# A new order of the first tile's steps on TensorE, ScalarE and VectorE, with the first diagonals made one at a time between steps of a recurrence

### What does this kernel compute?

```python
def gnn(seq, graph, e_weight, Wx, Wh, b):          # seq = layernorm(x)
    beta = seq @ e_weight / rowsum(graph)
    agg = einsum('blu,blm->bmu', beta, graph)
    h = 0
    for t in range(256):                           # one after the other
        h = tanh(agg[:, t] @ Wx + h @ Wh + b)
x = x + gnn(layernorm(x), adj, ...)
# ffn on layernorm(x), in 2 chunks of 128 positions per sequence:
scores, ind = top16 of pairs of (top16, top16) per position and head   # "route"
k = einsum('bnhk,bnhkd->bnhd', softmax(scores), keys_table[ind])
v = einsum('bnhk,bnhkd->bnhd', softmax(scores), values_table[ind])
x = x + causal_attention(q, k, v) @ Wo
```

### Which lines change?

The three lists of `FIRST_STEPS` are put in another order, and `diagonals` gets an argument: in the first tile, for heads 0 and 2, it runs one step of the recurrence behind each diagonal. Every step is still done once, and the 88 steps of the recurrence that lie in this tile stay 88.

```diff
 FIRST_STEPS = (
-    "r24 v7 s7 k0.0 a7 k0.1 o7 k0.2 k0.3 s0 r24 v1 a0 o0 s1 k2.0 a1 k2.1 o1 k2.2 k2.3 s2 y a2 o2 l q0 q1 "
-    "f0 q2 q3 f1 v3 s3 k4.0 a3 k4.1 o3 f2 k4.2 k4.3 s4 f3 a4 o4 v5 s5 k6.0 a5 k6.1 o5 k6.2 k6.3 d0 d1",
-    "D0.0 D0.1 D0.2 D0.3 r24 v7 x7 p7 r6 a7 r6 o7 r6 r6 v0 x0 p0 D2.0 D2.1 D2.2 D2.3 r24 v1 a0 o0 x1 p1 "
-    "r6 a1 r6 o1 r6 r6 v2 x2 p2 y n a2 o2 l q0 q1 f0 q2 q3 f1 D4.0 D4.1 D4.2 D4.3 v3 x3 p3 a3 o3 f2 v4 x4 "
-    "p4 f3 D6.0 D6.1 D6.2 D6.3 a4 o4 v5 x5 p5 a5 o5 w d0 d1 d2",
-    "k7.0 k7.1 k7.2 k7.3 r7 i7 r0 i0 k1.0 k1.1 k1.2 k1.3 r1 i1 r2 y i2 n o k3.0 S0 k3.1 S1 k3.2 k3.3 r3 "
-    "i3 S2 r4 i4 S3 C k5.0 k5.1 k5.2 k5.3 F0 r5 i5 F1 W R0 R3 d0 d1",
+    "r24 v7 s7 k0.0 k0.1 a7 k0.2 o7 k0.3 s0 r12 a0 r6 o0 r6 v1 s1 k2.0 k2.1 a1 k2.2 o1 k2.3 y s2 l q0 q1 f0 "
+    "f1 f2 f3 q2 q3 a2 o2 v3 s3 k4.0 k4.1 k4.2 k4.3 a3 o3 s4 a4 o4 v5 s5 k6.0 a5 k6.1 o5 k6.2 k6.3 d0 d1",
+    "D0.0 D0.1 D0.2 D0.3 r8 v7 r6 x7 r6 p7 a7 r6 o7 r6 v0 D2.0 x0 D2.1 p0 D2.2 a0 D2.3 r2 o0 r6 v1 r6 x1 r6 "
+    "p1 a1 r6 o1 r6 v2 y x2 n p2 l q0 q1 f0 D4.0 f1 D4.1 f2 D4.2 f3 D4.3 q2 q3 a2 o2 v3 x3 p3 v4 a3 o3 D6.0 "
+    "D6.1 D6.2 D6.3 x4 p4 w a4 o4 v5 x5 p5 a5 o5 d0 d1 d2",
+    "k7.0 k7.1 k7.2 k7.3 r7 i7 r0 i0 k1.0 k1.1 k1.2 k1.3 k3.0 k3.1 r1 i1 k3.2 k3.3 y r2 n i2 o S0 S1 r3 S2 i3 "
+    "S3 C r4 F0 i4 F1 W R0 k5.0 k5.1 k5.2 k5.3 r5 i5 R3 d0 d1",
 )
@@
-            def diagonals(n, c, h, k):
+            def diagonals(n, c, h, k, steps=0):
@@
                 for s in range(k * ROWS, k * ROWS + ROWS):
                     last = nc.scalar.activation(diag[:, s, :], ident[:, :], ACT.Copy, scale=w[:, c, h, s:s + 1])
+                    if s % ROWS < ROWS - 1:
+                        recur(min(steps, 1))
                 last.then_inc(diag_ready, 1)
+                recur(min(steps, 1))
@@
-                        diagonals(n, c, number(step), chunk_of(step))
+                        diagonals(n, c, number(step), chunk_of(step), 1 if first and number(step) < 4 else 0)
```

### What did one profiled run look like?

The page is one execution under the profiler, slowest core; times in us unless marked ns, Lnnn a source line. Parts: engine busy times, 40 slices in busy tenths (PEclk is TensorE's granted clock), DMA queues, the critical chain, the costliest instruction groups (busy, mean ns, idle before and its releaser), DMA issues.

```text
span 9479.9 us, 195566 instructions
## 1 busy us (share of the span) xinstructions
PE 8121.4 (86%) x50335; PEld 7137.7 (75%) x50335; DVE 7273.3 (77%) x30090; ACT 6114.9 (65%) x18725; POOL 6809.7 (72%) x7198
## 2 busy tenths in 40 slices
PE   6678888888888888888888888888888888888888
PEld 4577777777777777777777777777777777777777
DVE  2478778778778778778778778778778778778776
ACT  3356666666666666666666666666666666666665
POOL 0577777777777777777777777777777777777776
PEclk7689999999999999999999999999999999999999
DMA  2266667666666666666666667666666666667666
GB/s 64 81 196 224 227 215 232 223 219 226 230 214 229 227 220 222 225 216 229 224 219 227 223 219 230 228 214 229 225 219 228 224 217 228 225 218 230 225 219 206
DMA packets 668602, 2036.55 MB, mean 215 GB/s; under 512 B 150128, under 2 KB 177136, under 8 KB 667376
## 3 DMA queue, kind: packets, MB, share of 16 engines
q1 hardware_dynamic: 317968, 1074.93, 32.7%
q0 software_dynamic: 344832, 942.08, 32.4%
q10 hardware_dynamic: 4576, 5.44, 0.2%
HBM read 2017.66 MB, written 4.19 MB: 213 GB/s over the span
## 4 chain that ended last, share of the span: by engine, by line
DVE 32%; POOL 26%; issue 17%; PE 11%; ACT 8%; DMA 5%; ACTq 0%; DVEq 0%; POOLq 0%
POOL G L420 26%; DVE x_all L1172 8%; DMA G<-in_key_value_rows,idx 5%; DVE bank L1148 4%; PE bank L910 3%; ACT x_all L609 2%; DVE rowf L1302 2%; DVE hot L1297 2%; DVE hot L1290 2%; DVE spare L1185 2%; ACT diag L545 2%; PE bank L788 1%; PE bank L792 1%; DVE S L1181 1%; DVE S L1191 1%
## 5 line engine op out<-in xcount | busy, mean ns | idle before, releaser
L420 POOL DMA_INDIRECT G<-in_key_value_rows,idx x7184 | 6807.8, 948 | 2637.3 <-issue 2432.2
L910 PE MATMUL bank<-x_all 128*128 128x256 f32 x16128 | 3840.5, 386 | 74.7 <-ACT x_all L617 67.1
L910 PEld LDWEIGHTS bank<-x_all 128*128 128x128 f32 x16128 | 2993.4, 193 | 502.5 <-issue 142.8
L609 ACT ACTIVATE x_all<-x_all,e 128x128 f32<-128x128 f32 x8064 | 2542.9, 391 | 1052.6 <-DVE x_all L1172 1049.6
L1172 DVE SCALAR_TENSOR_TENSOR x_all<-counts,thr,bank 128x128 f32<-128x128 f32 x8064 | 2192.5, 340 | 153.5 <-ACT x_all L617 138.4
L617 ACT ACTIVATE x_all<-bank 128x512 f32<-128x512 f32 x2016 | 1180.4, 589 | 576.3 <-PE bank L896 404.8
L788 PE MATMUL bank<-diag,G 128*128 128x128 f32 x7168 | 1484.1, 291 | 18.3 <-ACT diag L545 8.7
L792 PE MATMUL bank<-G,diag 128*128 128x128 f32 x7168 | 1463.0, 288 | 0.0
L1148 DVE SCALAR_TENSOR_TENSOR bank<-G,w,bank 128x256 f32<-128x256 f32 x2925 | 1227.0, 482 | 259.6 <-DMA G<-in_key_value_rows,idx 232.3
L896 PE MATMUL bank<-ident,x_all 128*128 128x128 f32 x8064 | 1249.6, 284 | 199.8 <-ACT x_all L609 164.0
L896 PEld LDWEIGHTS bank<-ident,x_all 128*128 128x128 f32 x8064 | 981.7, 146 | 357.9 <-issue 216.8
(11 more groups left out here) (155 smaller groups left out, 8281.1 us busy)
## 6 DMA issues: line engine op xcount, KB each, us to landing
x_all<-in_dense_rows SPq DMA_DIRECT2D x2016, 512.0 KB
G<-in_key_value_rows,idx POOLq DMA_INDIRECT x7184
G<-in_adj SPq DMA_DIRECT2D x32, 256.0 KB, 2.9
x_t<-in_x SPq DMA_DIRECT2D x64, 64.0 KB
out_x<-y SPq DMA_DIRECT2D x64, 64.0 KB, 3.5
keys_bd<-in_pk_keys_t ACTq DMA_DIRECT2D x4, 128.0 KB, 2.9
wqpk_sb<-in_L_ffn_Wq_pk ACTq DMA_DIRECT2D x1, 512.0 KB, 4.4
wq_sb<-in_L_ffn_Wq ACTq DMA_DIRECT2D x1, 512.0 KB, 5.1
```

Source lines behind the costliest of these rows:

```text
L420: pool.indirect_dma_start(G[:, slot * ROWS + s, :], None, kv, bass.IndirectOffsetOnAxis(idx[:, c, col:col + 1], 0)).then_inc(landed[slot], 16)
L609: last = nc.scalar.activation(masked[:, g % W_RING, i, :], masked[:, g % W_RING, i, :], ACT.Copy, scale=e1[:, c, b:b + 1])
L910: last = nc.tensor.matmul(dense_ps, maskedT[:, g % 2, i, :], t_ring[:, g % T_RING, i, :], start=(g == 0 and i == 0), stop=(g == NGROUPS - ...
```

### How long did it take before?

| | value |
|---|---|
| median of three runs | 9515.72 us |
| the profiled execution's own time | 9482.58 us |
| span of its trace | 9479.9 us |
| granted TensorE clock, mean | 0.937 |
| busy: PE / DVE / POOL / ACT | 86% / 77% / 72% / 65% of the span |

### What was expected?

The prediction took GpSimd's gathers to bound the kernel: the second tile's first gather 22 us earlier, less 2 to 3 us for the loop's later start, gives 19 to 20 us, hence 9496 us, between 9482 and 9511.

### Did it help?

Run time stayed within half a per cent, down by 0.38%.

The changed kernel takes 9475.5 us, the median of six runs (9469.2 to 9496.8), against 9518.4 for the kernel before (six runs, 9508.2 to 9522.2). The ratio, which is not that of the two medians, is 0.9962, with a 95% interval from 0.9952 to 0.9972: 36 us faster, 27 to 46. The traced execution took 9469.2 us with a span of 9466.5; that is only 13.4 us less than the span before, but the traced execution of before, 9482.6 us, was quicker than any of its timed runs.

The account below looks back on a forecast made before the run.

Parts of the forecast that it names:

- The gathers set the end: Loop behind the first tile: GpSimd's gathers, 1.25 us each, 112 to a tile, 140 us, pace it.
- The recurrence ends near 400 us: First tile: the recurrence, which ended at 405.9 us before, was to end near 400 us.
- The diagonals between the steps: ScalarE, first tile: diagonals of 0.3 us fit into the 0.73 us idle after a tanh, saving about 8 us.
- Spreading the softmax steps: First tile, within the recurrence: spreading the heads' softmax steps saves some 5 us more.
- The row maximum behind k3.1: VectorE, first tile: r1 waits behind k3.1, whose rows land near 385 us, holding the recurrence; about 7 us given back.
- From the route's start to R0: First tile: 71 us to the gather before; k3 and k5, some 8 us each, move out; R0 ends near 457 us.
- some 9 us of waits for r3, r4 and i4: First tile, inside the route to R0: waits of some 9 us were expected to remain.
- The second tile's first gather near 459 us: GpSimd: this gather, needing R0 and k5.0's slot, starts near 459 us instead of 481.78, 22 us earlier.
- Not all of it arrives: Loop's start on VectorE: only 6 to 10 us earlier, behind R3 and d0, so 19 to 20 us of 22 arrive.

Follow-up runs that it names:

- The route's half alone: Against the kernel before: old order up to the recurrence's end with all diagonals in a row, the new order behind it; 9482.9 us, ratio 0.9960.

### Why the prediction had the way right and the size too small

The main cause: the gathers on GpSimd pace everything behind the first tile, and the change lets them run without a gap from the first tile into the second. The 7056 gathers of the other tiles take 8820 us at 1.25 us each, of the 8965 between the second tile's first gather and the last of all in the trace of before. In the first pair of traces the second tile's first gather moved from 481.78 to 453.45 us, 28.3 us earlier, because 31 us of waits in GpSimd's queue (14.8 for the second tile's first rows, 9.5 and 6.7 for slots that late sums freed) fell to about 1. The kernel became 36 us faster (interval 27 to 46); in a second series it was 32.7 by medians. That the end follows this gather, and not the start of the loop on VectorE, is shown: with the release of the second tile's gathers alone held back, so that they came 17.2 us later while the loop started where it did, the kernel lost 20.7 us (some 10 to 30 by its runs). A kernel with the new order only up to the recurrence's end has its gathers within 0.6 us of that one's and its loop 10 us later; the two took 9496.4 and 9495.3 us. That the end moves one for one is not shown so closely: see what stays open.

**The gathers set the end.** The prediction said so from 1.25 us for a gather and 112 gathers to a tile, and was right. The Trainium skill ("Perfetto Trace Analysis", What "DMA-bound" means) counts an issuing engine whose track is solid DMA slices as a bound of its own, and says that these slices are the making of descriptors and not the movement of data. The trace agrees: in the first tile the slices follow each other every 1.25 us, 0.95 of it busy, and the last of head 3's first four ends at 378.1 us, while the sum that waits for them starts at 380.2.

**The recurrence ends near 400 us: it ended at 397.8.** The forecast came from three terms: the first held, and the other two were wrong in opposite ways, so that the near hit was in part luck.
- The diagonals between the steps were to save 8 us. In the stretch before head 7's scores, where nothing else was moved, they saved 3.8, half of it, and 3.8 again in a second pair of traces of the two kernels. A step's 0.73 us of idle time on ScalarE does hold a diagonal of 0.39: the steps stayed 1.01 us apart.
- Spreading the softmax steps was to save 5 us. From the copy of head 7's keys to that of head 0's, the stretch grew instead, from 23.9 to 26.7 us. The steps of attention now stood in the way of the recurrence (one wait of 2.2 us for `o7`), and the granted clock of TensorE there was 0.72, where it had been 0.84. Part of that is the execution and not the order: in a second trace of the kernel before, the stretch took 26.1 us at 0.76, in one of the changed kernel 26.4 at 0.73. Either way nothing was saved. The next stretch, to head 1's copy, gained 6.0 us, head 0's own diagonals among it, and the last one 1.5.
- The row maximum behind k3.1 was to hold the recurrence for 7 us. The rows landed when forecast (k3.1 starts at 385.0 us), but the recurrence had got there only at 385.4, so it was held 1.5 us.

The four stretches sum to 8.5 us; less the 0.4 us by which the second trace came later to this part, that is the 8.2 us between the last tanh steps, near the forecast of 6. In the second pair of traces the four are 3.8, -0.3, 7.2 and -1.4 us, 9.3 together.

**From the route's start to R0: the mis-sized term.** The prediction left "some 9 us of waits for r3, r4 and i4", row maxima and an inverse of the first tile's attention, inside the route and had R0 done near 457 us. All three found their inputs ready; R0 was done at 448.9. From the route's start to R0's last step it now takes 51.0 us instead of 69.7. Of these 18.8 us, some 14 are the sums of head 3, moved ahead of the route, and of head 5, moved behind R0 (before, three chunks of the one took 5.7 us and the other 8.0, with the keys waiting); the rest is waits. The route also started 5 us sooner for standing ahead of r2, which the prediction did not count: the recurrence ended 8.2 us earlier, and the route began 13.1 us earlier.

**The second tile's first gather near 459 us, behind R0 and the first slots of head 5's sum: it started at 453.45 us and waited for neither.** R0 was done 4.5 us before, and head 5's sum gave up its first slots in time. GpSimd itself was still busy with the first tile: 128 gathers at 1.25 us behind a first one at 293.3 us give 453.3. The prediction did not ask where the gathers' own limit lay. Beyond it a quicker route has nothing to gain. That is why the two halves do not add up: the new order up to the recurrence's end alone brought the second tile's gather 10.4 us forward, the new order behind it alone 24.3, and both together 28.4.

**"Not all of it arrives": wrong.** The prediction took off 2 to 3 us because the loop itself would start only 6 to 10 us earlier, behind R3 and d0. It started 20.5 us earlier (472.0 against 492.4 us), and its start did not show in the time, as the two kernels with like gathers and unlike starts say. In the series on one chip the gains in time by medians (10.8, 12.0, 24.4 and 32.7 us for the new order up to the recurrence's end alone, the gathers held back, the new order behind it alone and the whole) follow the gains of the gather (10.4, 11.7, 24.3 and 28.4), with some 10 us of uncertainty on each gain in time. So the forecast had 22 us of the gather's 28.3, and gave 2 to 3 of them back.

**What stays open.** The measured 36 us exceed the 28 that the gathers show, though 28 lies within the interval. The traces show less than 28: from the second tile's first gather to the last of all it took 8964.9 and 8969.8 us in the two traces of the kernel before and 8977.9 and 8973.5 in the two of the changed one, so that the traced ends lie only 13.4 and 24.5 us earlier. This length differs from execution to execution, 8964.9 to 8987.0 us over seven traces of five kernels, and in the second series one kernel's runs spread over 23 to 40 us. So one for one rests on the medians, and whether some of the 8 us belongs to the change was not settled.

### What carries over to other kernels?

Where one engine's in-order queue paces a loop, look for that queue's gaps ahead of the loop, and ask of each what releases it; closing them moved the end here by about as much, as far as the noise of some 10 us lets one see, and the queue's own length from its first entry tells how much there is to gain at most. Put work that releases nothing early (here two sums on VectorE) just ahead of the critical route, where the engine waits, or just behind the step that releases the queue. Two changes that close the same gaps don't add.

### What did the runs show of the hardware?

The clock that TensorE is granted differs between executions of the same work, and a single pair of traces can mislead. Between the copies of head 7's and head 0's keys, nearly the same products and the same 24 steps of the recurrence run in either order. The windows (columns: length, busy time and instructions of each engine, granted clock, DMA share, GB/s) of the first trace of the kernel before and of its second:

```profile
329.04:352.98 23.94, 22.38 (x123) 17.67 (x122) 0.45 (x2) 8.49 (x32) 17.96 (x19) 0.84 0.36 105
```

```profile
334.57:360.71 26.14, 24.59 (x123) 19.33 (x122) 0.46 (x2) 8.47 (x31) 19.76 (x21) 0.76 0.37 105
```

and after:

```profile
325.59:352.33 26.74, 25.66 (x123) 20.56 (x122) 0.46 (x2) 8.36 (x32) 20.04 (x23) 0.72 0.36 104
```

The route's half alone, which keeps the old order here, took 25.5 us at 0.79; the three other traces with the new order took 26.4 to 26.5 at 0.73. Every trace with the new order thus has a lower clock than every one with the old, but by little, and that the order of the steps is the cause is not shown.

Parts of that stretch after:

```profile
331.00:336.90 5.90, 5.48 (x35) 4.45 (x36) 0.17 (x1) 2.36 (x9) 4.66 (x5) 1.00 0.38 110
340.00:347.00 7.00, 7.00 (x25) 5.63 (x25) 0.00 (x0) 1.66 (x6) 5.35 (x6) 0.50 0.38 112
348.00:352.00 4.00, 3.70 (x24) 2.90 (x24) 0.00 (x0) 1.44 (x6) 2.95 (x4) 1.00 0.36 108
```

The clock fell from the higher level (2.4 GHz) to the lower (1.2 GHz) in the middle and came back: the tanh steps lie 0.79 us apart up to 337.0 us, mostly 1.01 from 339.9 on, and 0.79 again from 348.1. TensorE had been busy for 5.48 of 5.90 us before it fell. In the first trace of before the higher level held to the end of this work; in the second it fell too, later and for a shorter time:

```profile
342.00:352.00 10.00, 9.41 (x64) 7.80 (x64) 0.00 (x0) 4.07 (x15) 7.56 (x9) 1.00 0.36 104
352.30:355.30 3.00, 3.00 (x10) 1.97 (x10) 0.00 (x0) 0.29 (x1) 2.33 (x3) 0.50 0.34 94
```

The gathers' pace, 0.95 us and 0.30 between two, was the same with the DMA engines busy to 0.36 in the first tile and to 0.7 in the loop. The very first gather came at 292.9 and 293.3 us in two traces and between 298.0 and 298.7 in five others, the kernel before among each, while the distances behind it repeated within 0.3 us.
